# Softmax and top-2 choice of a mixture-of-experts router made block by block inside the attention stage

**Trace summary.** How to read it: one execution, slowest core, us unless ns; L and a number is a source line. 1 busy time by engine, 2 the same in 40 slices (tenths; PEclk the granted TensorE clock), 3 DMA queues, 4 the chain that set the end, 5 groups by cost and what they waited for, 6 DMA issues and landing times. The chain is left out here.

```text
span 6467.5 us, 78599 instructions
## 1 busy us (share of the span) xinstructions
PE 6093.2 (94%) x25316; PEld 3907.4 (60%) x25316; DVE 4231.1 (65%) x5558; ACT 3554.5 (55%) x6449; POOL 5034.0 (78%) x3828
## 2 busy tenths in 40 slices
PE   7999999999999999999998699995999999999999
PEld 3444444444444444444443488884888888888887
DVE  6999999999999999999999467777000000000000
ACT  5667677767676776767676478872222222222221
POOL 6999999999999999999999687751454554554554
PEclk9999999999999999999999999997999999999999
DMA  3545554545555455545455234443566666666554
GB/s 123 166 166 166 168 167 164 168 166 165 170 165 169 164 171 166 167 166 170 165 163 165 90 104 124 122 137 47 178 190 183 181 189 183 183 188 182 175 170 123
DMA packets 564794, 1029.82 MB, mean 159 GB/s; under 512 B 90722, under 2 KB 259172, under 8 KB 529824
## 3 DMA queue, kind: packets, MB, share of 16 engines
q1 hardware_dynamic: 457280, 669.05, 32.3%
q0 software_dynamic: 107104, 355.74, 18.6%
HBM read 926.31 MB, written 88.60 MB: 157 GB/s over the span
## 5 line engine op out<-in xcount | busy, mean ns | idle before, releaser
L365 POOL TENSOR_TENSOR m_dbu<-m_du,m_bb 128x1024 f32<-128x1024 f32 x1024 | 2393.4, 2370 | 0.0
L743 PE MATMUL m_y_bank<-m_prod,m_ident 128*128 128x512 f32 x4096 | 1977.4, 612 | 143.3 <-POOL m_prod L374 143.3
L516 ACT ACTIVATE m_decay<-m_delta,m_a_neg 128x512 f32<-128x512 f32 x2048 | 1419.6, 695 | 724.8 <-DVE m_h L626 722.8
L743 PEld LDWEIGHTS m_y_bank<-m_prod,m_ident 128*128 128x128 f32 x4096 | 789.1, 196 | 1123.0 <-issue 907.1
L1750 DVE TENSOR_SCALAR e_ye<-e_ybank,e_share 128x256 f32<-128x256 f32 x270 | 118.2, 479 | 1769.0 <-PE e_ybank L1783 1769.0
L626 DVE TENSOR_TENSOR_SCAN m_h<-m_decay,m_h_end,m_dbu 128x512 f32<-128x512 f32 x1024 | 1258.4, 1265 | 3.4 <-ACT m_decay L516 2.5
L626 DVE TENSOR_TENSOR_SCAN m_h<-m_decay,m_dbu 128x512 f32<-128x512 f32 x1024 | 1196.2, 1204 | 13.8 <-ACT m_decay L516 13.2
L1731 ACT ACTIVATE e_a<-e_ubank 128x512 f32<-128x512 f32 x540 | 322.4, 597 | 1474.5 <-PE e_ubank L1774 1461.0
L374 POOL TENSOR_TENSOR m_prod<-m_h,m_cb 128x1024 f32<-128x1024 f32 x416 | 985.2, 2368 | 19.8 <-issue 15.0
L1774 PE MATMUL e_ubank<-e_xT,s_w 128*128 128x256 f32 x4320 | 979.2, 380 | 1.3 <-ACT e_xT L1722 1.3
L1783 PE MATMUL e_ybank<-s_w,e_a 128*128 128x256 f32 x4320 | 954.5, 379 | 0.7 <-ACT e_a L1731 0.7
(11 more groups left out here) (210 smaller groups left out, 6487.4 us busy)
## 6 DMA issues: line engine op xcount, KB each, us to landing
m_bb<-rows_bc SPq DMA_DIRECT2D x1024, 256.0 KB, 3.7
m_cv<-rows_bc SPq DMA_DIRECT2D x608, 256.0 KB, 3.9
m_cb<-rows_bc SPq DMA_DIRECT2D x416, 256.0 KB, 3.4
m_xin<-in_x SPq DMA_DIRECT2D x32, 512.0 KB, 5.6
m_xres<-in_x SPq DMA_DIRECT2D x32, 512.0 KB, 5.4
x<-m_xres SPq DMA_DIRECT2D x32, 512.0 KB, 5.9
a_xa<-x SPq DMA_DIRECT2D x64, 256.0 KB, 2.8
a_xr<-x SPq DMA_DIRECT2D x64, 256.0 KB, 3.1
```

The source lines that it names most:

```text
L365: nc.gpsimd.tensor_tensor(dbu[:, slot], du[:, q[1], p * PC:(p + 1) * PC], bb[:, slot].unsqueeze(1).to_broadcast([P, PC, T]), ALU.mult).the ...
L516: nc.scalar.activation(decay[:, cc], delta[:, r, c], ACT.Exp, scale=a_neg[:, c, n:n + 1]).then_inc(decay_done, 1)
L743: ins = nc.tensor.matmul(y_bank[:, cc], ident[:], prod[:, slot, cc], start=False, stop=(n == NS - 1))
```

**Timings so far.**

| what | value |
|---|---|
| profiled execution | 6469.26 us, span 6467.5 us |
| busy share of the span: PE, DVE, ACT, POOL | 94%, 65%, 55%, 78% |
| last router logits copied | 4381.20 us |
| constants of the routing stage on GpSimd | 4383.27 to 4389.13 us |
| six casts of constants on VectorE | 4391.28 to 4393.31 us |
| counting matmuls begin | 4413.36 us |
| prefix sum of the counts begins | 4419.00 us |
| token list complete | 4517.33 us |
| VectorE busy, 4460 to 4500 us | 40.00 of 40.00 us |
| TensorE, VectorE busy, 4000 to 4200 us (attention) | 200.00, 145.15 of 200.00 us |

**Task.**

```python
x = _ln(hidden_after_attn, ln2_weight, ln2_bias).reshape(-1, H)
probs = jax.nn.softmax(x.astype(jnp.float32) @ router_weight, axis=-1)   # 8 experts
top_p, top_i = jax.lax.top_k(probs, 2)
top_p = top_p / jnp.sum(top_p, -1, keepdims=True)
flat_exp = top_i.reshape(-1)
order = jnp.argsort(flat_exp)
...
within = jnp.arange(N * 2) - offsets[sorted_exp]
keep = within < cap                                                     # cap = 5120
slot = jnp.where(keep, sorted_exp * cap + within, N_EXP * cap)
...
act = jax.nn.gelu(jnp.einsum('ech,ehf->ecf', exp_in, moe_w1), approximate=False)
exp_out = jnp.einsum('ecf,efh->ech', act, moe_w2).reshape(N_EXP * cap, H)
moe = jnp.zeros((N, H)).at[padded_ids].add(exp_out * padded_probs[:, None])
return hidden_after_attn + moe.reshape(S, B, H)
```

**Change tried.** The logits stay on chip. In attention, VectorE works through 21 small operations for each finished block (128 partitions x 16 tokens x 8 experts), three in a step over seven steps, and ScalarE makes the exponential between them; the last block is done after the last step. Shares, chosen experts (now bfloat16) and marks lie in a new tile that the routing stage reads. There, VectorE makes only the two one-hot tiles from the marks, the counting matmuls take bfloat16, and the experts of the blocks are worked out on GpSimd as soon as the blocks per expert are known. The order of the constants is changed, and the shares are stored at the start of the stage.

```diff
@@ -964,15 +968,8 @@
                     store_base(k)
                 for k in items(step, NORM2 + 1):
                     store_n2(k)
-                for k in items(step, ROUTER + 1):
-                    if k % GROUPS == GROUPS - 1:
-                        sp.wait_ge(router_taken, k + 1)
-                        sp.dma_start(logits[k // GROUPS], lg[:, k // GROUPS % 2]).then_inc(lg_stored, 16)
-            sp.wait_ge(router_taken, ITEMS)
-            sp.dma_start(logits[BLOCKS - 1], lg[:, (BLOCKS - 1) % 2]).then_inc(lg_stored, 16)
             for done in base_stored + n2_stored:
                 sp.wait_ge(done, 16 * (ITEMS // 2))
-            sp.wait_ge(lg_stored, 16 * BLOCKS)
...
@@ -1119,11 +1119,18 @@
             def take_router(k):
                 b, s = part(k)
                 wait(act, router_made, k + 1)
-                wait(act, lg_stored, 16 * (b - 1))
+                wait(act, chosen_done, OPS * (b - 1))
                 nc.scalar.copy(lg[:, b % 2, s], side[:, side_index["router", k] % SIDE_BANKS, 0:SP2 * EXPERTS].rearrange(
                     "p (s e) -> p s e", s=SP2)).then_inc(router_taken, 1)
+            def exponent_of_logits(b):
+                act.wait_ge(chosen_done, OPS * b + CENTRED)
+                nc.scalar.activation(lg[:, b % 2], lg[:, b % 2], ACT.Exp).then_inc(exped, 1)
             for step in range(STEPS):
+                for k in items(step, ROUTER + 2):
+                    if k % GROUPS == GROUPS - 1:
+                        exponent_of_logits(k // GROUPS)
...
+            exponent_of_logits(BLOCKS - 1)
...
+            def choose(b, part_of):
+                prob = lg[:, b % 2]
+                tiles = slice(b, (S - 1) * BLOCKS + b + 1, BLOCKS)
+                chosen, weight, mark = choice.chosen[:, tiles], choice.gate[:, tiles, 0], choice.gate[:, tiles, 1]
+                n = [OPS * b + (0, 2, 5, 8, 11, 14, 17)[part_of]]
+                tt = nc.vector.tensor_tensor
+                def after_last(ins):
+                    n[0] += 1
+                    ins.then_inc(chosen_done, 1)
+                    dve.wait_ge(chosen_done, n[0])
+                def per_token(x):
+                    return x.unsqueeze(2).to_broadcast([P, S, EXPERTS])
+                desc = choice.desc[:].unsqueeze(1).to_broadcast([P, S, EXPERTS])
+                if part_of == 0:
+                    dve.wait_ge(router_taken, GROUPS * (b + 1))
+                    after_last(nc.vector.reduce_max(line[:], prob, axis=AXX))
+                    after_last(tt(prob, prob, per_token(line[:]), ALU.subtract))
+                if part_of == 1:
+                    dve.wait_ge(exped, b + 1)
+                    after_last(nc.vector.reduce_sum(line[:], prob, axis=AXX))
+                    after_last(nc.vector.reciprocal(line[:], line[:]))
+                    after_last(tt(prob, prob, per_token(line[:]), ALU.mult))
+                if part_of in (2, 4):
+                    k = part_of // 2 - 1
+                    after_last(nc.vector.reduce_max(top[:, k], prob, axis=AXX))
+                    after_last(tt(work[:], prob, per_token(top[:, k]), ALU.is_equal))
+                    after_last(tt(work[:], work[:], desc, ALU.mult))
+                if part_of == 3:
+                    after_last(nc.vector.reduce_max(mark[:, :, 0], work[:], axis=AXX))
+                    after_last(tt(chosen, per_token(mark[:, :, 0]), desc, ALU.is_equal))
+                    after_last(nc.vector.scalar_tensor_tensor(out=prob, in0=chosen, scalar=-2.0, in1=prob,
+                                                              op0=ALU.mult, op1=ALU.add))
+                if part_of == 5:
+                    after_last(nc.vector.reduce_max(mark[:, :, 1], work[:], axis=AXX))
+                    after_last(tt(work[:], per_token(mark[:, :, 1]), desc, ALU.is_equal))
+                    after_last(tt(chosen, chosen, work[:], ALU.add))
+                if part_of == 6:
+                    after_last(tt(line[:], top[:, 0], top[:, 1], ALU.add))
+                    after_last(nc.vector.reciprocal(line[:], line[:]))
+                    for k in range(TOPK):
+                        after_last(tt(weight[:, :, k], top[:, k], line[:], ALU.mult))
+                    assert n[0] == OPS * (b + 1)
             for step in range(STEPS):
                 for k in items(step, PROBS):
...
+                if b >= 0 and part_of < PARTS:
+                    choose(b, part_of)
+            for part_of in range(PARTS):
+                choose(BLOCKS - 1, part_of)
         @block.tensor
         def _(pe):
...
+class Choice:
+    def __init__(self, nc, ctx):
+        al = Allocator(nc, ctx, "c_")
+        self.gate = al.sb("gate", [P, TOKENS // P, 2, TOPK])
+        self.chosen = al.sb("chosen", [P, TOKENS // P, EXPERTS], BF16)
+        self.desc = al.sb("desc", [P, EXPERTS])
...
-        raw = sb("raw", [P, B, S, E])
-        chosen = sb("chosen", [P, TILES, E])
-        earlier = sb("earlier", [P, P])
+        ones_h = sb("ones_h", [P, P], BF16)
+        earlier = sb("earlier", [P, P], BF16)
-        passed_e = sb("passed_e", [P, NB, E])
+        passed_e = sb("passed_e", [P, E, NB])
...
         @block.sync
         def _(sp):
-            sp.dma_start(raw[:], logits.rearrange("b p s e -> b p (s e)").rearrange("b p z -> p b z")).then_inc(loaded, 16)
             sp.dma_start(shared.ln2[:], w["ln_vecs"]).then_inc(shared.ln_loaded, 16)
-            sp.wait_ge(gates_made, 2)
             sp.dma_start(n2[:, H:ROW].rearrange("(t p) z -> p t z", p=P),
-                         gate[:].rearrange("p t z k -> p t (z k)")).then_inc(gates_stored, 16)
+                         choice.gate[:].rearrange("p t z k -> p t (z k)")).then_inc(gates_stored, 16)
             sp.wait_ge(gates_stored, 16)
         @block.gpsimd
         def _(pool):
+            nc.gpsimd.memset(ones_h[:], 1.0).then_inc(const, 1)
+            nc.gpsimd.memset(earlier[:], 1.0).then_inc(const, 1)
+            pool.wait_ge(const, 2)
+            nc.gpsimd.affine_select(out=earlier[:], in_=earlier[:], compare_op=ALU.is_gt, fill=0.0,
+                                    base=0, pattern=[[1, P]], channel_multiplier=-1).then_inc(const, 1)
+            nc.gpsimd.memset(ones[:], 1.0).then_inc(const, 1)
...
-            pool.wait_ge(rows_made, 1)
+            made = [0]
+            def after_last(ins):
+                made[0] += 1
+                ins.then_inc(rows_done, 1)
+                pool.wait_ge(rows_done, made[0])
+            pool.wait_ge(step, STEP_BLOCKS)
+            for e in range(E):
+                ins = nc.gpsimd.tensor_scalar(passed_e[:, e], block_f[:], blocks_to[:, e:e + 1], None, ALU.is_ge)
+            after_last(ins)
+            for half in (4, 2, 1):
+                after_last(nc.gpsimd.tensor_tensor(passed_e[:, 0:half], passed_e[:, 0:half], passed_e[:, half:2 * half], ALU.add))
+            after_last(nc.gpsimd.tensor_scalar(expert_f[:], passed_e[:, 0], float(E - 1), None, ALU.min))
+            after_last(nc.gpsimd.tensor_scalar(shared.mark_of[:], expert_f[:], -1.0, float(E), ALU.mult, ALU.add))
+            after_last(nc.gpsimd.tensor_scalar(expert_f[:], expert_f[:], float(P), row_f[:], ALU.mult, ALU.add))
+            after_last(nc.gpsimd.tensor_copy(shared.weight_row[:], expert_f[:]))
             for n in range(2):
                 load_expert(nc, w, shared, n)
...
-            act.wait_ge(step, STEP_CENTRED)
-            nc.scalar.activation(prob[:], prob[:], ACT.Exp).then_inc(exped, 1)
             act.wait_ge(step, STEP_ROW)
...
-            pe.wait_ge(const, CONST + 1)
-            pe.wait_ge(step, STEP_CHOSEN)
+            pe.wait_ge(const, 3)
             for half in range(2):
                 part = slice(half * TILES // 2, (half + 1) * TILES // 2)
                 nc.tensor.matmul(within[:, part].rearrange("p t e -> p (t e)"), earlier[:],
-                                 chosen[:, part].rearrange("p t e -> p (t e)"), start=True, stop=True)
-                ins = nc.tensor.matmul(total[:, part].rearrange("p t e -> p (t e)"), ones[:],
-                                       chosen[:, part].rearrange("p t e -> p (t e)"), start=True, stop=True)
+                                 choice.chosen[:, part].rearrange("p t e -> p (t e)"), start=True, stop=True)
+                ins = nc.tensor.matmul(total[:, part].rearrange("p t e -> p (t e)"), ones_h[:],
+                                       choice.chosen[:, part].rearrange("p t e -> p (t e)"), start=True, stop=True)
             ins.then_inc(counted, 1)
...
-            dve.wait_ge(loaded, 16)
-            after_last(nc.vector.tensor_copy(prob[:].rearrange("p (s b) e -> p b s e", b=B), raw[:]))
-            after_last(nc.vector.reduce_max(line[:], prob[:], axis=AXX))
-            after_last(tt(prob[:], prob[:], per_token(line[:]), ALU.subtract))
-            assert n[0] == STEP_CENTRED
+            for k in range(TOPK):
```

(101 more changed lines are left out.)

**Predicted.** VectorE's serial routing chain and TensorE's pace in attention were taken to set the end. Gains of 23 us in the chain and 3.5 in the token list, less 1.5 allowed in attention, gave 25 us: 6445 us, 6437 to 6455.

**Effect.** The edit hardly moved the run time (-0.38%).

The kernel takes 6448.35 us (median of 6 runs, 6444.95 to 6450.89) against 6470.70 before (6 runs), a gain of 22.4 us between the medians. The recorded ratio of the runs is 0.9962, with a 95% interval from 0.9953 to 0.9972. The forecast was 6445 us, 6437 to 6455.

The account below looks back on a forecast made before the run.

Parts of the forecast that it names:

- The main cause: Between last logits copy and prefix sum: most of VectorE's routing-stage chain replaced, about 15 us for 37.8, 23 us gained.
- full steps of attention absorb the small operations: In attention: three small operations per step add about 1 us to VectorE, which should be absorbed.
- the wait that was to absorb them: In attention: VectorE's wait for TensorE's projection, 65.6 us in 28 steps, 2.3 us in each.
- The chain: Last logits copy to prefix sum: last block 6.5 us, boundary 0.5, GpSimd's constants 5.9, casts 2.0; about 15 us.
- hide behind the constants: Routing stage: two one-hot operations and shorter bfloat16 matmuls run during GpSimd's constants, 5.9 us, adding nothing to the chain.
- Finding the expert of each block of slots on GpSimd in place of VectorE: Token list, paced by VectorE: six operations leave VectorE, the first 1.28 us, an estimated 3.5 us for all.
- Delay inside attention: In attention: small operations should be absorbed by VectorE's wait; 1.5 us allowed in all.
- The way to end slower: In attention: VectorE's answers to TensorE 1 us late in each of some 50 steps, 50 us, 6495 us; slower 0.03.

**Why the prediction was right, and where its terms were off.**

**The main cause was named rightly.** Softmax and choice of the experts left the serial chain between attention and the token list. From the last copy of the logits to the prefix sum of the counts the kernel before took 37.80 us and the kernel after 16.03; with the choice alone put back into the routing stage it took 30.68 us, and the kernel 6463.0 us in place of 6448.4 (the kernel before took 6472.4 us beside it, and 6470.7 beside the kernel after). So 14.65 of the 21.77 us are the move of the choice. Keeping the logits on chip, alone, saved 3.54 us. The rest, 3.58 us, lies between that run and the one with the choice put back, which has bfloat16 counts as well: VectorE waited 1.40 us for the counts there, and 5.26 us with float32. The shares depend on the order: the kernel after with float32 counts took 16.92 us for this stretch, so that beside float32 counts moving the choice, with the new order of the constants, was worth some 17.3 us, from 34.26.

**Why small pieces inside attention are cheap while wide ones behind it are dear.** The work is not less: VectorE is busy 7.6 us longer. At 128 elements an operation took 0.29 us and at 1024 elements 1.22 us, so eight small ones cost nearly twice one wide one; it pays only because seven of the eight blocks are done where VectorE has time to spare. From the first copy of logits to the 41st attention took 432.9 us before and after, and the same with the small operations doubled.
The Trainium skill, "VectorE: DVE Perf Modes", on the TRN2 errata, gives (N+151)/0.96 for a float32 operation on two tensors, in ns; an estimate by it is 291 ns for 128 elements and 1224 for 1024, and the trace agrees.

**That full steps of attention absorb the small operations was right; the wait that was to absorb them hardly did.** The forecast put them into VectorE's wait for TensorE's projection, 2.3 us in a full step. Between 3900 and 4200 us they took 17.6 us, but that wait fell only from 65.6 to 64.3 us. The normalisation behind them took 27.3 us in place of 36.3, and VectorE's other idle time shrank by 6.9 us. Why the normalisation became shorter was not tested. Before, it ran beside GpSimd's work: in one step its two operations took from 4101.70 to 4103.00 us, and GpSimd's operation beside them ended at 4103.04. The projection's wait was the reserve behind that: with the small operations doubled it fell to 43.7 us, still without delay in the full steps. So the forecast's reason would have sufficed, but it is not what made the move cheap here.

**The chain was sized a little short: 15 us forecast, 16.03 measured.** The last block's choice was estimated at 6.5 us and took 6.83; the stage boundary 0.5 and 0.49; the constants that GpSimd makes for the routing stage 5.9 and 6.33; VectorE's casts of them 2.0 and 2.38. That the one-hot operations and the counting matmuls hide behind the constants was right: VectorE sat idle for 3.90 us after the one-hot operations, and with float32 counts in the kernel after the prefix sum still followed the casts without a wait for TensorE. So bfloat16 counts, which save 3.9 us of waiting where the choice lies on the chain, shorten no wait beside the other parts of the change.

**Finding the expert of each block of slots on GpSimd in place of VectorE: 3.5 us forecast, 3.58 measured, and 0.94 given back.** The time from the first one-hot group to the complete list fell from 81.28 to 77.70 us; it was 81.28 in both kernels with this work on VectorE and 77.6 to 77.7 in all four with it on GpSimd. The step that the forecast left out is what GpSimd's share of it does to VectorE ahead of the list: while GpSimd works on float32 tiles, one operation of VectorE took 1.72 us in place of 1.22, and the stretch from the prefix sum to the first one-hot group grew from 17.05 to 17.99 us.

**Delay inside attention: 1.5 us allowed, 2.95 measured, of which about 1 us can be charged to the change.** With no choice in attention it took 737.2 us in two kernels and 739.44 in a third, against 740.17 and 740.48 in two with it. Of the 2.95 us, 0.89 lie ahead of the first logits copy, where no choice has been made. From copy 40 to copy 50 the kernels without a choice there scatter between 70.9 and 73.7 us, and the kernel after took 72.9. Only behind copy 50, where steps are short and the next normalisation waits for GpSimd, do the kernels part: 51.3 to 52.2 us without the choice, 53.0 and 53.4 with it, and 62.1 with twice the operations.

**The way to end slower, every step delayed by 1 us and 6495 us in all, did not come about.** With the operations doubled, the kernel took 6462.3 us, and all of that delay lay behind copy 40, as the full steps end.

The sum, 25 us of gain, stood against 22.4 measured (6470.70 to 6448.35 us). By the traces, the misses are 1.0 us in the chain, 0.9 in the contention and about 1.5 in attention; their total of 20.8 us also holds 1.4 us of scatter from ahead of attention, which no change reached.

**What to carry to other kernels.**

When a serial stage works on rows that an earlier pipelined stage finishes bit by bit, do its row-wise part there in small pieces, if the engine concerned has time to spare in each step, and look at the steps in which the pipeline drains, where there is less of it. The longest wait of that engine is not always the one that gives way: compare the waits and the durations of the operations after the move with those before. After the move ask what ends last: here it is constants on GpSimd, so that a second saving, the cheaper counts, was worth nearly nothing. Undoing one part at a time shows parts that overlap: the counts saved 3.9 us of waiting with one partner, and with another there was no such wait.

**What was unexpected of the hardware.**

GpSimd and VectorE delay each other in both directions. GpSimd's affine select over the same 128 x 128 bfloat16 tile took 0.29 us beside a VectorE reduction, with one input, when the choice was put back into the routing stage, and 1.00 us beside VectorE's operation on two tensors in the kernel after. Its memset of that tile took 0.21 us beside the operation on two tensors, but 0.75 beside a VectorE copy of 0.71 us when the choice was put back. VectorE's product of 1024 elements took 1.72 us in place of 1.22 while GpSimd worked. The Trainium skill, "SBUF — State Buffer", section "Who interferes with whom", says that a VectorE instruction with two inputs in SBUF contends with a GpSimd instruction that reads SBUF and not with one that only writes it, and that VectorE in a two-port mode, which a copy can enter, contends with GpSimd too: whichever issues first keeps the shared ports for its whole instruction. The readings fit that.
